# Root of the first two layer norms' variances by a power on POOL, products of zeros ahead on PE, eye copies on ACT, and new call orders

## The chip, the cores and the metric

The kernel runs on the 8 cores of one Trainium2 chip. Every core runs the same program on its own eighth of the batch (8 of 64 sequences); the cores exchange nothing. The metric is the device time of the slowest core in microseconds.

## The reference

Two layers over x of shape (64, 64, 256), float32. Layer 0 is cross attention with 32 query heads on 8 key heads (head width 8), a residual and a layer norm. Layer 1 is an RWKV block: layer norm, token shift, a five-fold mix with tanh, decay, a scan over the 64 tokens, a norm per head, a gate, a projection with residual, then a layer norm and a feed-forward with residual.

```python
scores = einsum('bkgld,bksd->bkgls', x @ Wq + bq, ctx @ Wk + bk) * scale + mask
x = LN(softmax(scores) @ (ctx @ Wv + bv) @ Wo + bo + x) * gamma + beta     # variance + 1e-6
xn = LN(x) * ln1_w + ln1_b;  sx = shift(xn) - xn                           # variance + 1e-5
xxx = tanh((xn + sx * maa_x) @ maa_w1) @ maa_w2                            # five of them
x5 = xn + sx * (maa_stack + xxx)
w = exp(-exp(time_decay + tanh(x5[1] @ decay_w1) @ decay_w2))
r, k, v, g = x5[3] @ Wr.T, x5[0] @ Wk.T, x5[2] @ Wv.T, silu(x5[4] @ Wg.T)
for t: a = k v^T;  out = r . (u * a + s);  s = a + w * s
x = x + (headnorm(out) * gn_w + gn_b) * g @ Wo.T
xn2 = LN(x) * ln2_w + ln2_b;  xk, xr = xn2 + shifted * ffn_maa_k, ffn_maa_r
x = x + sigmoid(xr @ Wr.T) * (relu(xk @ Wk.T) ** 2 @ Wv.T)
```

## The kernel before

A core's 8 sequences are two groups of 4 (index i), each of 256 tokens; in token-major stages a group is two tiles of 128 tokens (index m). Each engine has a list of calls written out by hand, and every call waits for semaphores of its producers; an engine never changes the order of its list.

Loads. SP issues, in order, c(0), x(0), the early part of the constants (block-diagonal mask, ones, identity; semaphore cst_in), c(1), x(1), wo, the rest of the constants, and then the rows, xtok and the weights of layer 1. ACT issues wk, wq, vec and the two masks.

Start. POOL sets six areas to zero (zeros), and PE waits for that and for c and wk. PE makes k_proj, v_proj and q_proj; DVE copies the identity twice into the lower half of q2 (the eyes, L797), scales bq, and evicts k (k_ev, L578), builds the first key block (kbdf, L587) and evicts v (L599); ACT evicts q (q_ev L834, q_ev2 L842). POOL builds the other key blocks (kbdg, L1057).

Attention, per sequence b and half gp of the heads: qk on PE, max and subtraction on DVE (softmax, L608, L612), exp on ACT (L848), tr on PE, pt_ev on ACT (L854), pv on PE for numerator and denominator, rcpf on ACT (L862, L864), o_ev on DVE (L618). Then wo, residual0 (L625), and two layer norms: spread0 and spread1 (L631, L633) give mean and variance, rsqrt0 and rsqrt1 on ACT (L869, L871: exp(-0.5 ln(v + eps))) the root, ugf, x0f and normal1 (L648, L654, L659) apply them. All small functions go through the helper mm (L276) on PE, so PE's lines are told apart by tiles and shapes.

Layer 1: tr1 (L376), xn1f (L890), w1mm, xxxe/xxxp/xxxf (and xxg..) for tanh, w2mm, mixes and mixb, add_x on POOL (L1131, L1133), dec1, v1mm, k1mm, r1mm, gmm, dec2, wf; then, in four pairs d, vrep on PE, outer (L723) and scan (L732) on DVE, receivep (L1122) on POOL or receive (L737) on DVE; rk1f on POOL (L1115), rukmm, bonusf (L717), ggate (L712). acc sums over the state, attf, centerb/centerg, squareg, varg and rsqrtg make the norm per head, xhgf (L743) and gate (L750, L752) apply it; wo1, res2 (L756), spread2, normal2, tr2 (L526), xn2f, shift2, mixk/mixr (L770), fkmm, frmm, fvmm, rkf, outf and the store follow for each of the four tiles.

## Time and profile before

| what | us |
|---|---|
| median of 3 runs | 133.07 (132.2, 133.07, 133.48) |
| the profiled execution, its own time | 133.63 |
| its span, slowest core (7) | 131.8 |
| spans of cores 0 to 7 | 129.6, 128.7, 129.7, 129.8, 129.9, 130.5, 130.2, 131.8 |
| busy on core 7: PE, DVE, ACT, POOL | 114.6, 101.5, 77.1, 47.9 |

The profile is of one execution; its span runs from the first to the last instruction of a core, and the execution's own time is 1.83 us longer than the longest span. Busy time of PE is modelled from matmuls that overlap. A row of a timeline merges like instructions; what stands in brackets is the engine's idle time before it and who ended it. Cores start alike and differ by a few microseconds in what follows.

### The profile page before, as it was taken

What the parts mean: (1) busy time and instruction counts of PE and PEld (TensorE: products, weight loads), DVE (VectorE), ACT (ScalarE), POOL (GpSimd) and SP (SyncE); (2) the same over time, 40 slices, a digit from 0 to 9 for tenths busy, and PEclk for the clock granted to TensorE, in tenths of its full rate; (3) what the DMA queues carried; (4) which work ended last, traced back from release to release, by engine and by line L of the source; (5) the groups of instructions that cost most, each with busy time, mean ns of one, the idle gap of its engine ahead of it and who ended that gap; (6) DMA issues with size and microseconds to landing.
All of it is one profiled execution on the core that took longest, in us unless ns stands there. A gap on an engine that the chain in (4) does not pass through costs nothing.

```text
span 131.8 us, 2451 instructions; the slowest of 8 cores (128.7 to 131.8 us)
## 1 busy us (share of the span) xinstructions
PE 114.6 (87%) x888; PEld 73.4 (56%) x888; DVE 101.5 (77%) x200; ACT 77.1 (59%) x199; POOL 47.9 (36%) x51
## 2 busy tenths in 40 slices
PE   0399999999999989799799999989871989799990
PEld 0287354536467466578456865853420735586970
DVE  0062694897799783299949799999999996999762
ACT  0305236958668777968691873470557605958960
POOL 7009008960000000059187769991299300000000
PEclk9999999999999999999999999999997579999987
DMA  4999996000000000000000000000000000000013
GB/s 69 246 273 324 374 319 232 4 0 5 0 2 7 0 0 5 0 0 0 5 0 0 2 0 0 5 0 0 0 0 2 2 0 0 0 5 0 0 53 107
DMA packets 3484, 6.73 MB, mean 51 GB/s; under 512 B 1040, under 2 KB 1936, under 8 KB 3216
## 3 DMA queue, kind: packets, MB, share of 16 engines
q1 hardware_dynamic: 2880, 6.00, 14.1%
q10 hardware_dynamic: 592, 0.58, 1.6%
q8 instruction: 7, 0.11, 0.4%
q14 instruction: 5, 0.04, 0.1%
HBM read 6.05 MB, written 0.52 MB: 50 GB/s over the span
## 4 chain that ended last, share of the span: by engine, by line
PE 55%; DVE 28%; issue 9%; DMA 4%; ACT 3%; DVEq 0%
PE bank L276 47%; DVE wide L732 10%; PE bank L341 7%; DMA w_sb<-w 4%; DVE mid L700 3%; DVE wide L723 3%; DVE stat L631 1%; DVE mid L743 1%; DVE mid L707 1%; DVE small L717 1%; PE bank L376 1%; DVE mid L770 1%; DVE wide L737 1%; DVE mid L659 1%; PE bank L526 1%
## 5 line engine op out<-in xcount | busy, mean ns | idle before, releaser
L276 PE MATMUL bank<-mid,w_sb 128*128 128x256 f32 (+3 forms) x160 | 27.9, 356 | 0.7 <-ACT mid L923 0.2
L276 PEld LDWEIGHTS bank<-mid,w_sb 128*128 128x128 f32 (+2 forms) x160 | 21.6, 184 | 7.1 <-issue 2.8
L1133 POOL TENSOR_TENSOR mid<-mid,xn 128x512 f32<-128x512 f32 x8 | 9.8, 1234 | 31.4 <-DVE mid L700 31.1
L732 DVE TENSOR_TENSOR_SCAN wide<-bank,wide 128x512 f32<-128x512 f32 x16 | 18.4, 1203 | 0.1
L1122 POOL TENSOR_TENSOR wide<-small,wide 128x1024 f32<-128x1024 f32 x6 | 14.0, 2357 | 6.2 <-DVE wide L732 6.2
L276 PE MATMUL bank<-wide 128*64 128x512 f32 x64 | 16.1, 608 | 0.0
L608 DVE TENSOR_REDUCE mx<-bank 128x8 f32<-128x512 f32 x16 | 11.0, 685 | 5.2 <-PE bank L276 5.0
L276 PE MATMUL bank<-small,cst 32*128 32x512 f32 (+1 forms) x40 | 12.1, 590 | 1.7 <-DVE wide L723 0.7
L854 ACT COPY wide<-bank 128x512 f32<-128x512 f32 x16 | 9.4, 585 | 7.2 <-PE bank L341 7.1
L276 PE MATMUL bank<-w_sb,mid 128*128 128x256 f32 x48 | 13.0, 419 | 0.1
L276 PE MATMUL bank<-small,w_sb 128*128 128x256 f32 (+1 forms) x24 | 8.1, 490 | 5.6 <-DMA w_sb<-w 5.6
L612 DVE TENSOR_TENSOR wide<-bank,mx 128x512 f32<-128x512 f32 x16 | 11.1, 692 | 1.1
L848 ACT ACTIVATE wide<-wide 128x512 f32<-128x512 f32 x16 | 9.7, 629 | 3.9 <-DVE wide L612 3.9
L1057 POOL TENSOR_TENSOR wide<-small,cst 128x512 f32<-128x512 f32 x6 | 6.4, 1098 | 13.8 <-DVE small L578 13.8
L276 PEld LDWEIGHTS bank<-w_sb,mid 128*128 128x128 f32 x48 | 9.4, 207 | 2.8 <-DVE mid L752 1.2
L341 PEld LDWEIGHTS bank<-cst,wide 128*128 128x128 f32 x64 | 6.9, 140 | 6.8 <-ACT wide L848 4.1
L341 PE MATMUL bank<-cst,wide 128*128 128x128 f32 x64 | 10.1, 283 | 0.0
L723 DVE TENSOR_TENSOR wide<-small,bank 128x1008 f32<-128x1008 f32 x8 | 9.6, 1196 | 0.2
L276 PEld LDWEIGHTS bank<-small,w_sb 128*128 128x128 f32 (+1 forms) x24 | 5.0, 223 | 8.2 <-issue 7.3
L276 PE MATMUL bank<-wide,cst 128*32 128x128 f32 (+1 forms) x160 | 8.8, 338 | 0.0
L869 ACT ACTIVATE stat<-stat,eps 128x1 f32<-128x1 f32 x12 | 3.6, 299 | 7.4 <-DVE stat L633 7.2
L276 PE MATMUL bank<-w_sb,small 128*64 128x64 f32 (+1 forms) x80 | 7.4, 294 | 0.0
(100 smaller groups left out, 191.9 us busy)
## 6 DMA issues: line engine op xcount, KB each, us to landing
w_sb<-w SPq DMA_DIRECT2D x1, 1536.0 KB, 13.6
w_sb<-w SPq DMA_DIRECT2D x1, 1120.0 KB, 11.2
small<-cT SPq DMA_DIRECT2D x2, 256.0 KB, 5.9
small<-xT SPq DMA_DIRECT2D x2, 256.0 KB, 6.8
xb<-xtok SPq DMA_DIRECT2D x2, 256.0 KB, 9.2
out<-mid SPq DMA_DIRECT2D x4, 128.0 KB, 1.7
rowv_sb<-rowv SPq DMA_DIRECT2D x1, 384.0 KB, 8.8
cst<-consts SPq DMA_DIRECT2D x1, 344.0 KB, 9.9
```

Of the source, the lines that this page charges most:

```text
L276: return nc.tensor.matmul(out, lhsT, rhs, start=start, stop=stop, skip_group_check=True)
L341: last = nc.tensor.transpose(T[i]["bank"][2][:, p * P:(p + 1) * P], T[i]["prob"][b % 2][:, at:at + P], C["ident"])
L608: v.tensor_reduce(m, sc, AXX, ALU.max).then_inc(S["mx"], 1)
L612: v.tensor_tensor(t["prob"][b % 2][:, gp * GROUP:(gp + 1) * GROUP].rearrange("p (k s) -> p k s", k=KV), sc, m.unsqueeze(2).broadcast_to([P ...
L700: v.scalar_tensor_tensor(half(T[i]["mix"][n], c), half(T[i]["bank"][(k + 1) % 4][:, :], c), V(f"maa{n}", c), half(T[i]["sx1"], c), ALU.add ...
L723: v.tensor_tensor(columns(T[i]["a"], d)[:, :, :, 1:L], for_both_columns(T[i]["k1"])[:, :, :, 0:L - 1], columns(T[i]["vrep"][:, :], 0)[:, : ...
L732: v.tensor_tensor_scan(column(T[i]["a"], j), T[i]["bank"][0][:, :], column(T[i]["a"], j), 0.0, ALU.mult, ALU.add).then_inc(S["s"], 1)
L848: s.activation(probs, probs, ACT.Exp).then_inc(S["exp"], 1)
L854: s.copy(T[i]["probT"][b % 2][:, gp * GROUP:(gp + 1) * GROUP], T[i]["bank"][2][:, :]).then_inc(S["pt_ev"], 1)
L1057: g.tensor_tensor(T[i]["kbd"][:, b * GROUP:(b + 1) * GROUP].rearrange("p (k s) -> p k s", k=KV), T[i]["kT"][:, b * L:(b + 1) * L].unsqueez ...
L1122: g.tensor_tensor(a, for_both_columns(T[i]["r1"]), a, ALU.mult).then_inc(S["rsp"], 1)
L1133: g.tensor_tensor(seqs(T[i]["mix"][n]), seqs(T[i]["mix"][n]), now(T[i]["xn1"][:, :]), ALU.add)\
```

## The change

- The root of the variances of the first two norms (rsqrt0 and rsqrt1, four pairs each of ACT instructions) becomes root0 and root1 on POOL: an addition of eps and a power of -0.5, both on 128x1. The third norm and the norm per head stay on ACT.
- PE makes five products of zeros (warm) from the first area that POOL clears, before it waits for the rest.
- The two copies of the identity go from DVE to ACT (eye).
- The load of the early constants goes from SP's third place to ACT's fourth, that of wq from ACT's second place to SP's third.
- All four call lists are written anew. The diff, its lists cut to the lines that are spoken of:

```diff
 
             load_c(0)
             load_x(0)
-            sp.dma_start(cst[:, 0:EARLY], consts[:, 0:EARLY]).then_inc(S["cst_in"], 16)
+            load_w0(AT["wq"], AT["wo"], "wq_in")
             load_c(1)
             load_x(1)
             load_w0(AT["wo"], AT["wo"] + W0_COLS["wo"], "wo_in")
...
-            pe.wait_ge(S["zeros"], 1)
-            k_proj(0); v_proj(0); q_proj(0); v_proj(1); qk(0, 0, 0); qk(0, 0, 1); k_proj(1); qk(0, 1, 0)
-            tr(0, 0, 0); qk(0, 1, 1); q_proj(1); tr(0, 0, 1); qk(0, 2, 0); qk(0, 2, 1); tr(0, 1, 0); pv(0, 0)
...
-            pv(1, 2); tr(1, 3, 1); pv(1, 3); w2mm(0, 0); w2mm(0, 1); w2mm(0, 2); w2mm(0, 3); wo(1, 0); wo(1, 1)
-            w2mm(0, 4); dec1(0); v1mm(0); k1mm(0); r1mm(0); tr1(1, 0); tr1(1, 1); dec2(0); vrep(0, 0); w1mm(1)
...
-            vrep(0, 3); dec1(1); rukmm(0); k1mm(1); r1mm(1); dec2(1); vrep(1, 0); gmm(1); vrep(1, 1); acc(0, 0)
-            acc(0, 1); centerb(0, 0); centerb(0, 1); centerg(0, 0); varg(0, 0); vrep(1, 2); centerg(0, 1)
-            vrep(1, 3); rukmm(1); varg(0, 1); wo1(0, 0); centerb(1, 0); centerb(1, 1); acc(1, 0); acc(1, 1)
-            wo1(0, 1); tr2(0, 0); centerg(1, 0); centerg(1, 1); varg(1, 0); varg(1, 1); tr2(0, 1); fkmm(0, 0)
...
+            def warm(i, n):
+
+                pe.wait_ge(S["warm"], 1)
+                for _ in range(n):
+                    mm(T[i]["bank"][3][:, 0:TOK], T[i]["xgd"][:, 0:P], T[i]["xgd"])
+                pe.wait_ge(S["zeros"], 1)
+
+            warm(0, 5); k_proj(0); v_proj(0); q_proj(0); v_proj(1); q_proj(1); qk(0, 0, 0); k_proj(1)
+            qk(0, 0, 1); qk(0, 1, 0); tr(0, 0, 0); qk(0, 1, 1); tr(0, 0, 1); qk(0, 2, 0); tr(0, 1, 0)
...
+            tr(1, 1, 1); qk(1, 3, 0); tr(1, 2, 0); qk(1, 3, 1); tr1(0, 0); tr1(0, 1); pv(1, 1); tr(1, 2, 1)
+            w1mm(0); tr(1, 3, 0); pv(1, 2); tr(1, 3, 1); w2mm(0, 0); w2mm(0, 1); w2mm(0, 2); w2mm(0, 3)
+            pv(1, 3); w2mm(0, 4); wo(1, 0); dec1(0); wo(1, 1); v1mm(0); k1mm(0); r1mm(0); tr1(1, 0); tr1(1, 1)
+            dec2(0); vrep(0, 0); w1mm(1); vrep(0, 1); gmm(0); w2mm(1, 0); w2mm(1, 1); vrep(0, 2); w2mm(1, 2)
+            w2mm(1, 3); w2mm(1, 4); v1mm(1); vrep(0, 3); dec1(1); k1mm(1); r1mm(1); dec2(1); vrep(1, 0)
+            rukmm(0); gmm(1); vrep(1, 1); acc(0, 0); vrep(1, 2); acc(0, 1); vrep(1, 3); centerb(0, 0)
+            centerg(0, 0); centerb(0, 1); rukmm(1); varg(0, 0); centerg(0, 1); varg(0, 1); centerb(1, 0)
+            acc(1, 0); acc(1, 1); wo1(0, 0); wo1(0, 1); centerg(1, 0); centerb(1, 1); tr2(0, 0); centerg(1, 1)
+            varg(1, 0); varg(1, 1); fkmm(0, 0); tr2(0, 1); wo1(1, 0); wo1(1, 1); frmm(0, 0); fvmm(0, 0)
+            tr2(1, 0); tr2(1, 1); frmm(0, 1); fkmm(0, 1); fkmm(1, 0); fkmm(1, 1); frmm(1, 0); frmm(1, 1)
+            fvmm(0, 1); fvmm(1, 0); fvmm(1, 1)
...
             def kbdf(i, b=0):
-
-
+                if i == 0:
+                    dve.wait_ge(S["cst_in"], 16)
                 dve.wait_ge(S["k_ev"], i + 1)
                 dve.wait_ge(D["m_in"][i], 16)
                 k3 = [P, KV, L]
...
             v.memset(ones[:, :], 1.0).then_inc(S["ready"], 1)
-            dve.wait_ge(S["cst_in"], 16)
-            for i in range(GROUPS):
-                v.tensor_copy(T[i]["q2"][64:P, :].rearrange("p (g t) -> p g t", t=L),
-                              C["ident"][64:P, 64:P].unsqueeze(1).broadcast_to([64, 4 * NB, L]))\
-                    .then_inc(S["eyes"], 1)
             dve.wait_ge(S["vec_in"], 16)
             v.tensor_scalar(bqs[:, :], vec_sb[:, 0:2], SCALE, None, ALU.mult).then_inc(S["bqs"], 1)
             dve.wait_ge(S["wk_in"], 16)
             dve.wait_ge(S["zeros"], 1)
-            k_ev(0); kbdf(0, 0); v_ev(0); softmax(0, 0, 0); softmax(0, 0, 1); softmax(0, 1, 0)
...
-            softmax(1, 3, 1); o_ev(1, 1); xxgp(0); xxxp(0); shift1(0); o_ev(1, 2); o_ev(1, 3); mixes(0, 0)
-            mixes(0, 1); residual0(1, 0); mixes(0, 2); add_x0(0); spread0(1, 0); residual0(1, 1); decp(0)
...
-            outer(0, 3); decp(1); scan(0, 2); scan(0, 3); outer(1, 0); bonusf(0); receive(0, 3); outer(1, 1)
-            scan(1, 0); scan(1, 1); outer(1, 2); gatep(1); scan(1, 2); xhgf(0, 0); ggate(1); outer(1, 3)
-            xhgf(0, 1); gate(0, 0); scan(1, 3); bonusf(1); receive(1, 3); res2(0, 0); gate(0, 1); spread2(0, 0)
...
+            v_ev(0); k_ev(0); kbdf(0, 0); v_ev(1); softmax(0, 0, 0); softmax(0, 0, 1); softmax(0, 1, 0)
...
+            softmax(1, 3, 1); shift1(0); o_ev(1, 1); xxxp(0); o_ev(1, 2); xxgp(0); mixes(0, 0); mixes(0, 1)
+            mixes(0, 2); o_ev(1, 3); add_x0(0); residual0(1, 0); spread0(1, 0); decp(0); ugf(1, 0); x0f(1, 0)
+            residual0(1, 1); spread0(1, 1); spread1(1, 0); ugf(1, 1); x0f(1, 1); spread1(1, 1); normal1(1, 0)
+            normal1(1, 1); outer(0, 0); scan(0, 0); xxxp(1); shift1(1); outer(0, 1); gatep(0); xxgp(1)
+            mixes(1, 0); mixes(1, 1); add_x0(1); mixes(1, 2); outer(0, 2); scan(0, 1); ggate(0); decp(1)
+            outer(0, 3); scan(0, 2); scan(0, 3); outer(1, 0); bonusf(0); receive(0, 3); outer(1, 1); scan(1, 0)
+            gatep(1); outer(1, 2); scan(1, 1); ggate(1); outer(1, 3); scan(1, 2); scan(1, 3); bonusf(1)
+            receive(1, 3); xhgf(0, 0); gate(0, 0); xhgf(0, 1); gate(0, 1); res2(0, 0); spread2(0, 0)
...
+            normal2(0, 1); gate(1, 0); gate(1, 1); mixr(0, 0); res2(1, 0); spread2(1, 0); res2(1, 1)
+            spread2(1, 1); normal2(1, 0); shift2(0, 1); normal2(1, 1); mixr(0, 1); mixk(0, 1); rgatep(0, 0)
+            shift2(1, 0); mixk(1, 0); shift2(1, 1); mixk(1, 1); mixr(1, 0); rkf(0, 0); mixr(1, 1); outf(0, 0)
+            rgatep(0, 1); rgatep(1, 0); rkf(0, 1); rgatep(1, 1); outf(0, 1); rkf(1, 0); outf(1, 0); rkf(1, 1)
             outf(1, 1)
...
         @block.scalar
@@ -841,6 +844,12 @@
                     rows = slice(64 * h, 64 * h + 64)
                     s.activation(T[i]["q2"][0:64, (2 + h) * TOK:(3 + h) * TOK], T[i]["bank"][3][rows, 0:TOK],
                                  ACT.Identity, bias=bqs[rows, 1:2], scale=SCALE).then_inc(S["q_ev2"], 1)
+
+            def eye(i):
+
+                act.wait_ge(S["cst_in"], 16)
+                s.copy(T[i]["q2"][64:P, :].rearrange("p (g t) -> p g t", t=L),
+                       C["ident"][64:P, 64:P].unsqueeze(1).broadcast_to([64, 4 * NB, L])).then_inc(S["eyes"], 1)
 
...
-            def rsqrt0(i, m):
-                rsqrt_of(i, m, 0, 0, "mv0", "rstd0")
-
-            def rsqrt1(i, m):
-                rsqrt_of(i, m, 1, 1, "mv1", "rstd1")
-
...
             act.dma_start(w0_sb[:, 0:AT["wq"]], w0[:, 0:AT["wq"]]).then_inc(S["wk_in"], 16)
-            act.dma_start(w0_sb[:, AT["wq"]:AT["wo"]], w0[:, AT["wq"]:AT["wo"]]).then_inc(S["wq_in"], 16)
             act.dma_start(vec_sb[:, :], vec).then_inc(S["vec_in"], 16)
-            for i in range(GROUPS):
-                act.dma_start(T[i]["kT"][64:P, :], mask[i]).then_inc(D["m_in"][i], 16)
+            act.dma_start(T[0]["kT"][64:P, :], mask[0]).then_inc(D["m_in"][0], 16)
+            act.dma_start(cst[:, 0:EARLY], consts[:, 0:EARLY]).then_inc(S["cst_in"], 16)
+            act.dma_start(T[1]["kT"][64:P, :], mask[1]).then_inc(D["m_in"][1], 16)
 
             s.preload_act_table_set("natural_log_exp_and_others")
             act.wait_ge(S["bqs"], 1)
             act.wait_ge(S["ready"], 1)
-            q_ev(0); q_ev2(0); expo(0, 0, 0); expo(0, 0, 1); pt_ev(0, 0, 0); pt_ev(0, 0, 1); expo(0, 1, 0)
...
-            rcpf(1, 1); xxxe(0); pt_ev(1, 3, 0); xxge(0); rcpf(1, 2); pt_ev(1, 3, 1); xxxf(0); rcpf(1, 3)
-            xxgf(0); mixb(0, 3); mixb(0, 4); dece(0); rsqrt0(1, 0); decf(0); rsqrt0(1, 1); v1f(0); k1f(0)
-            rsqrt1(1, 0); rsqrt1(1, 1); r1f(0); xn1f(1, 0); xn1f(1, 1); wf(0); xxxe(1); xxge(1); xxxf(1); ge(0)
-            xxgf(1); mixb(1, 3); gatef(0); dece(1); mixb(1, 4); v1f(1); decf(1); r1f(1); k1f(1); wf(1)
-            attf(0, 0); attf(0, 1); squareg(0, 0); ge(1); gatew(0); gatef(1); rsqrtg(0, 0); squareg(0, 1)
...
+            eye(0); q_ev(0); eye(1); q_ev2(0); q_ev(1); q_ev2(1); expo(0, 0, 0); expo(0, 0, 1); pt_ev(0, 0, 0)
+            expo(0, 1, 0); pt_ev(0, 0, 1); pt_ev(0, 1, 0); expo(0, 1, 1); expo(0, 2, 0); pt_ev(0, 1, 1)
...
+            expo(1, 2, 0); pt_ev(1, 1, 1); rcpf(1, 0); expo(1, 2, 1); pt_ev(1, 2, 0); xn1f(0, 0); xn1f(0, 1)
+            pt_ev(1, 2, 1); rcpf(1, 1); expo(1, 3, 0); expo(1, 3, 1); xxge(0); xxxe(0); pt_ev(1, 3, 0); xxxf(0)
+            rcpf(1, 2); pt_ev(1, 3, 1); xxgf(0); rcpf(1, 3); mixb(0, 3); dece(0); v1f(0); decf(0); mixb(0, 4)
+            k1f(0); r1f(0); xn1f(1, 0); xn1f(1, 1); wf(0); xxge(1); xxxe(1); xxxf(1); ge(0); xxgf(1); gatef(0)
+            mixb(1, 3); mixb(1, 4); dece(1); v1f(1); decf(1); k1f(1); r1f(1); wf(1); ge(1); attf(0, 0)
+            gatef(1); gatew(0); gatew(1); attf(0, 1); squareg(0, 0); squareg(0, 1); rsqrtg(0, 0); rsqrtg(0, 1)
+            attf(1, 0); rsqrt2(0, 0); attf(1, 1); squareg(1, 0); xn2f(0, 0); squareg(1, 1); rsqrt2(0, 1)
+            rsqrtg(1, 0); rsqrtg(1, 1); xn2f(0, 1); kkf(0, 0); rsqrt2(1, 0); rsqrt2(1, 1); rexp(0, 0)
+            xn2f(1, 0); xn2f(1, 1); rgatef(0, 0); kkf(0, 1); rexp(0, 1); kkf(1, 0); kkf(1, 1); rexp(1, 0)
...
                 pool.wait_ge(S["vec_in"], 16)
                 fold(W["w1"], "w1", w1f, "maax", "w1f", "w1g")
+
+            def root(i, m, n, k, after, done):
+
+                rstd = rstds(T[i], n)[:, m:m + 1]
+                pool.wait_ge(S[after], 2 * i + m + 1)
+                g.tensor_tensor(rstd, moments(T[i], n)[:, 2 * m + 1:2 * m + 2], eps[:, k:k + 1], ALU.add).then_inc(S[done], 1)
+                pool.wait_ge(S[done], 4 * i + 2 * m + 1)
+                g.tensor_tensor(rstd, rstd, eps[:, 2:3], ALU.pow).then_inc(S[done], 1)
+
+            def root0(i, m):
+                root(i, m, 0, 0, "mv0", "rstd0")
+
+            def root1(i, m):
+                root(i, m, 1, 1, "mv1", "rstd1")
 
...
             for i in range(GROUPS):
-                g.memset(T[i]["xgd"], 0.0)
+                last = g.memset(T[i]["xgd"], 0.0)
+                if i == 0:
+                    last.then_inc(S["warm"], 1)
                 g.memset(T[i]["decd"], 0.0)
                 last = g.memset(T[i]["vbd"], 0.0)
             last.then_inc(S["zeros"], 1)
             pool.wait_ge(S["ready"], 1)
             pool.wait_ge(S["cst_in"], 16)
-            kbdg(0, 1); kbdg(0, 2); kbdg(0, 3); kbdg(1, 1); kbdg(1, 2); kbdg(1, 3); row1f(0); xbf(0); row1f(1)
-            w1fold(0); xbf(1); add_x(0, 1); restf(0); add_x(0, 2); add_x(0, 3); rk1f(0); e0f(0); s8uf(0)
-            restf(1); e0f(1); add_x(0, 4); receivep(0, 0); add_x(1, 1); add_x(1, 2); add_x(1, 3); add_x(1, 4)
-            receivep(0, 1); receivep(0, 2); receivep(1, 0); rk1f(1); row2f(0); row2f(1); receivep(1, 1)
-            receivep(1, 2)
+            kbdg(0, 1); row1f(0); s8uf(0); kbdg(0, 2); kbdg(0, 3); kbdg(1, 1); w1fold(0); kbdg(1, 2); xbf(0)
+            xbf(1); row1f(1); kbdg(1, 3); root0(0, 0); root0(0, 1); root1(0, 0); root1(0, 1); add_x(0, 1)
+            add_x(0, 2); root0(1, 0); add_x(0, 3); root0(1, 1); restf(0); root1(1, 0); root1(1, 1); e0f(0)
+            rk1f(0); restf(1); add_x(0, 4); add_x(1, 1); add_x(1, 2); add_x(1, 3); e0f(1); receivep(0, 0)
+            add_x(1, 4); receivep(0, 1); rk1f(1); row2f(0); row2f(1); receivep(0, 2); receivep(1, 0)
+            receivep(1, 1); receivep(1, 2)
 
```

## Rows read from the trace of the kernel before

**Rows 1.** Spans of the cores.

```profile
core 5: 130.5 us, clock 0.974
...
core 7: 131.8 us, clock 0.965
```

**Rows 2.** DVE's timeline (start, us, engine, line, operation): first softmax, cores 7, 5.

```profile
14.30 0.69 DVE L608 TENSOR_REDUCE mx<-bank 128x8 f32<-128x512 f32 x1 [3.47 <-PE bank L276]
...
13.42 0.69 DVE L608 TENSOR_REDUCE mx<-bank 128x8 f32<-128x512 f32 x1 [0.75 <-PE bank L276]
```

**Rows 3.** PE's timeline at the start, core 7 (as below unless said).

```profile
5.56 1.51 PE L276 MATMUL bank<-small,w_sb 128*64 128x256 f32 x3 [5.56 <-DMA w_sb<-w]
...
9.13 3.18 PE L276 MATMUL bank<-small,w_sb 128*128 128x256 f32 x8
...
12.24 1.15 PE L276 MATMUL bank<-w_sb,small 128*64 128x64 f32 x32
...
13.22 1.89 PE L276 MATMUL bank<-wide 128*64 128x512 f32 x8
...
18.38 1.99 PE L276 MATMUL bank<-small,w_sb 128*128 128x256 f32 x8
```

**Rows 4.** SP's timeline: issue of x of group 1.

```profile
2.58 0.43 SPq L234 DMA_DIRECT2D small<-xT  x1
```

**Rows 5.** DMA issues, us to landing: x of group 1, cores 7, 5.

```profile
small<-xT SPq DMA_DIRECT2D x1, 256.0 KB, 8.0
...
small<-xT SPq DMA_DIRECT2D x1, 256.0 KB, 9.0
```

**Rows 6.** DVE's timeline: eye copies on core 7, then on core 5.

```profile
7.71 1.30 DVE L797 COPY wide<-cst 64x1024 f32<-64x1024 f32 x2 [6.78 <-DMA cst<-consts]
...
9.56 1.29 DVE L797 COPY wide<-cst 64x1024 f32<-64x1024 f32 x2 [8.63 <-DMA cst<-consts]
```

**Rows 7.** Stretches: busy us (x) of PE, PEld, DVE, ACT, POOL; clock, DMA, GB/s.

```profile
47.00:53.00 6.00, 5.18 (x85) 3.79 (x82) 3.49 (x9) 4.82 (x13) 0.00 (x0) 1.00 0.01 3
...
53.00:60.00 7.00, 6.32 (x71) 4.84 (x72) 4.63 (x13) 5.63 (x18) 2.51 (x3) 1.00 0.00 0
...
60.00:66.00 6.00, 5.24 (x25) 3.96 (x23) 5.71 (x14) 4.33 (x15) 2.98 (x3) 1.00 0.01 3
...
100.00:107.00 7.00, 4.60 (x10) 3.15 (x10) 6.96 (x11) 3.70 (x9) 3.44 (x2) 0.52 0.01 2
```

**Rows 8.** ACT's timeline: first exponential; one root, in two steps.

```profile
15.75 0.63 ACT L848 ACTIVATE wide<-wide 128x512 f32<-128x512 f32 x1 [2.43 <-DVE wide L612]
...
64.72 0.30 ACT L869 ACTIVATE stat<-stat,eps 128x1 f32<-128x1 f32 x1 [1.07 <-DVE stat L633]
...
65.05 0.20 ACT L871 ACTIVATE stat<-stat 128x1 f32<-128x1 f32 x1
```

**Rows 9.** POOL's timeline: smallest product, the end of its idle time, a large product.

```profile
23.38 0.20 POOL L1050 TENSOR_TENSOR xn<-row,ones 128x8 f32<-128x8 f32 x1
...
57.49 1.18 POOL L1133 TENSOR_TENSOR mid<-mid,xn 128x512 f32<-128x512 f32 x1 [29.06 <-DVE mid L700]
...
60.47 1.27 POOL L1131 TENSOR_TENSOR mid<-mid 128x512 f32<-128x512 f32 x1
```

**Rows 10.** DVE's timeline: scans of group 1 and work of group 0 among them.

```profile
92.26 4.56 DVE L732 TENSOR_TENSOR_SCAN wide<-bank,wide 128x512 f32<-128x512 f32 x4
...
100.76 0.39 DVE L743 TENSOR_TENSOR mid<-bank,small 128x256 f32<-128x256 f32 x1
...
103.12 0.60 DVE L750 TENSOR_TENSOR mid<-mid 128x256 f32<-128x256 f32 x1
...
103.75 0.43 DVE L752 TENSOR_TENSOR mid<-mid 128x256 f32<-128x256 f32 x1
```

**Rows 11.** PE's timeline: rukmm(0), rukmm(1).

```profile
81.11 1.13 PE L276 MATMUL bank<-small,s8u 128*128 128x256 f32 x4
...
101.89 2.04 PE L276 MATMUL bank<-small,s8u 128*128 128x256 f32 x4 [2.79 <-DVE small L712]
```

More of the change, by code:

```diff
@@ L54 @@
     "wk_in", "vec_in", "wq_in", "cst_in", "wo_in", "cst2_in", "w1a_in", "w1b_in", "rows_in", "bqs", "ready", "eyes",
-    "zeros", "xb", "w1f", "w1g", "s8u",
+    "zeros", "warm", "xb", "w1f", "w1g", "s8u",
     "k_mm", "k_ev", "kbd", "kbdg", "q_mm", "q_ev", "q_ev2", "v_mm", "v_ev",
@@ new lines, in _ @@
+            softmax(0, 1, 1); softmax(0, 2, 0); k_ev(1); softmax(0, 2, 1); kbdf(1, 0); softmax(0, 3, 0)
+            o_ev(0, 0); softmax(0, 3, 1); softmax(1, 0, 0); softmax(1, 0, 1); o_ev(0, 1); softmax(1, 1, 0)
+            softmax(1, 1, 1); o_ev(0, 2); softmax(1, 2, 0); o_ev(0, 3); softmax(1, 2, 1); residual0(0, 0)
+            spread0(0, 0); residual0(0, 1); ugf(0, 0); spread0(0, 1); ugf(0, 1); x0f(0, 0); spread1(0, 0)
+            x0f(0, 1); spread1(0, 1); normal1(0, 0); normal1(0, 1); o_ev(1, 0); softmax(1, 3, 0)
```

41 lines of the change are left out of this document (10 added, 31 removed).

## Prediction

> **What bounds the kernel now.** I read the spans of the cores first: eight cores run the same program, the slowest sets the time [rows 1]. Beside them I put the moment at which VectorE's first softmax starts on two of them [rows 2]. Span minus that moment is 130.5 - 13.42 = 117.1 us on core 5 and 131.8 - 14.30 = 117.5 on core 7. So what lies behind the first softmax costs nearly the same on both, and the slowest core is the one that starts late. There are two questions: how early can the worst core start, and does the new order shorten the 117 us?
>
> The start, by PE's timeline on core 7 [rows 3]: PE's first product waits for the weights until 5.56. q_proj(0) then takes 3.18 us for eight instructions, while q_proj(1), the same eight, later takes 1.99. That is 0.40 against 0.25 each: most of the first eight ran at the lower of the clock's two levels, 1.2 instead of 2.4 GHz, after 5.5 us of idleness. The loads are the other limit: x of group 1 is issued at 2.58 us [rows 4] and lands 8.0 us later on core 7 (10.6), 9.0 later on core 5 (11.6) [rows 5]. The early constants have landed when VectorE's eye copies start, at 7.71 on core 7 and 9.56 on core 5 [rows 6].
>
> Then the table by stretches, to see where PE has holes [rows 7]. Attention is PE's; from 47 us there are holes of 0.82, 0.68 and 0.76 us in 47 to 53, 53 to 60 and 60 to 66, together 2.26. Later the scans make VectorE the bound: in 100 to 107 it is busy 6.96 of 7.00 us and PE 4.60, and PE's granted clock there is 0.52.
>
> **The change part by part.**
>
> Products of zeros. Five matmuls, ten instructions, start with the first memset of xgd and last 4.0 to 5.0 us at 0.40 to 0.50 each (twice the 0.25 of rows 3). From about 1 us on they end at 5 to 6, where the weights land at 5.56 [rows 3]; so they cost nothing, or 0.5 us at the worst. They should leave PE at its upper level early in the projections: 3.18 - 1.99 = 1.2 us of q_proj(0) on core 7 goes, and a like share of k_proj and v_proj.
>
> The loads. wq goes from second on ACT's queue to third on SP's, the constants from third on SP's to fourth on ACT's, vec from third to second. The bytes ahead of x of group 1 stay the same, so I leave its landing where it is. wq takes the constants' place and should land when they did, 7.7 on core 7 and 9.6 on core 5 [rows 6]; the constants about 1 us later than now. Eye, kbdf and POOL's kbdg wait for them, and so does every product with ident; all this is hidden as long as the scores wait for q_proj(1) anyway (next part). Without that cover it costs the microsecond. On POOL row1f(0) and s8uf(0) now stand ahead of kbdg(0, 2) and wait for loads issued behind x of group 1 (2.58 us); qk(0, 2) comes six products of PE behind the first scores, so this is hidden as long as those loads land before about 17 us, and costs their lateness beyond it.
>
> q_proj(1) now stands ahead of the first scores. Core 5: wq at 9.6, q_proj(0) 1.99 to 11.6, v_proj(1) 1.15 to 12.75, q_proj(1) 1.99 to 14.75 (x there since 11.6), and the first softmax 1.1 behind the start of the scores (13.22 to 14.30 in rows 3 and 2): 15.8, against 13.42. But 1.99 us of PE's work is then already done, and attention is bound by PE, so this counts as 13.85: 0.4 lost. Core 7 in the same way: 7.7, 9.7, 10.85, 12.85, 13.95, less 1.99 is 11.95 against 14.30: 2.3 won. So the worst core of this execution becomes one like core 5: 130.5 + 0.4 = 130.9 against 131.8, that is -0.9. Bounds: -2.3, if wq lands early on all cores, and +0.5, if the loads alone decide.
>
> Eyes on ACT. VectorE loses two copies, 1.30 us [rows 6], ahead of its first eviction. ACT gains two of 1024 columns; at 0.63 for 512 [rows 8] I take at most 1.26 each. ACT was idle 2.43 us ahead of that first exponential [rows 8], and q_proj gates it still; cost nothing, 0.1 us (2.52 - 2.43) if it is queued right behind.
>
> Root on POOL. On ACT a pair takes 0.30 + 0.20 us and 0.03 between them [rows 8]; eight pairs leave it, 4 us, but ACT is not the bound there. POOL's pair is an add and a power on 128x1; no row shows a power. Below: a product of 128x8 takes 0.20, so 0.4 a pair; above: one of 128x512 takes 1.27 [rows 9], so 1.5 with a cheap add. I take 0.7, by the small row, since the work is one column. Group 0's roots find POOL idle (29.06 us until 57.49), and PE has attention of group 1 to run meanwhile. Group 1's roots queue behind add_x(0,2) and add_x(0,3), the latter two steps of about 1.27: root0(1,1) can come 2.5 us late, and x0f, spread1, normal1 and tr1 stand behind it. PE runs wo, v1mm, k1mm and r1mm meanwhile (60 to 66, busy 5.24 of 6), so at 0.7 the roots fit. At 1.5 three of them on one path add 3 x 0.8 = 2.4 us.
>
> The order in the middle. w2mm(0,0) goes ahead of pv(1,3), and ACT makes xxx ahead of the last copy of pT, which aims at the holes of rows 7; but wo(1,0) now waits for o_ev(1,3), which moved behind the mixes, and w2mm(1,4) for xxgp(1), moved behind gatep(0). Between nothing and the 2.26 us of holes I take -0.3.
>
> The tail. xhgf(0,0), xhgf(0,1) and gate(0,0) leave VectorE's list among the scans of group 1: 0.39 + 0.39 + 0.60 + 0.43 = 1.8 us [rows 10], by which receive(1,3) and the sums acc(1) come earlier. In exchange wo1(0,0), four instructions as in rukmm's 1.13 [rows 11], stands behind acc(1,1) and group 0 loses its lead. -1.8 + 1.13 is -0.7, bounds -1.8 and +0.7; I take -0.5.
>
> Sum against this execution's 133.63 us (span 131.8 and 1.83 around it): -0.9 - 0.3 - 0.5 = -1.7, **131.9 us**. The median of the runs, 133.07, is 0.56 lower; if that is a lesser delay at the start, it is what the first term takes away, and 131.9 stands for it too. The forecast's own range is 130.6 to 133.2. About 1%, 1.33 us, is what a measurement of this kernel can tell from no change.
>
> **The rivals.**
>
> One, slower: PE's lower clock moves into the tail. Now PE idles 2.79 us ahead of rukmm(1), which takes 2.04 us instead of rukmm(0)'s 1.13 [rows 11]; a mean of 0.52 over 7 us is 6.7 us at half clock, and it ends where the tail begins, under cover of VectorE. In the new order PE has little from ggate(1) to bonusf(1), over 4.56 us of scans [rows 10]: rukmm(1), two varg and one centerg. If the clock falls there, the tail starts slow: a product loses 0.45 of its slow time (1 - 1.13/2.04), so half of the 6.7 us costs 1.5 and all of it 3.0: 133.4 to 134.9, say 134.3. It decides from 1.2 us on, that is with 2.7 us of slow tail. Against it: in the new list each vrep waits for VectorE, so the clock may fall before rukmm(1) and be back by the tail. The Trainium skill (TensorE: Matmul & The Clock Gate, section "Why this matters for your kernels") warns of PE idle gaps between bursts of matmuls; the 2.04 us agree.
>
> Two: the root on POOL is dear. At 1.5 a pair 131.9 + 2.4 = 134.3. For it: the queue behind add_x. Against: one column. A pause at the first root would act in the same way on group 0, for as long as it outlasts PE's cover. The Trainium skill, GPSIMD Engine Reference, section 2.1, has such a pause, about 6 us of code loading at the first call of a freshly loaded kernel; by the page the time would be near 136, and no run here shows it yet.
>
> Three, nothing gained at the start: the worst core has late loads, +0.4 on the median in place of -0.9: 133.07 + 0.4 - 0.3 - 0.5 = 132.7.
>
> Four, better: wq lands early everywhere, -2.3 in place of -0.9: 130.5.
>
> **How the numbers follow.** Forecast 0.42, one 0.25, two 0.09 (the pause 0.02 of it), three 0.14, four 0.10. Faster by over 1% (below 131.7): 0.45 of the forecast, all of four, a fifth of three: 0.33 rounded up. Slower by over 1% (above 134.4): nearly half of one and of two, and 0.1 for what reading two lists against each other overlooks: 0.25. Within: 0.42. The range 130.0 to 134.9 leaves out a tenth at either end.
>
> **What would show it.** Right: products of zeros from about 1 us; q_proj(0) near 2.0 us on every core; span minus first softmax near 117.3 - 2.0 - 0.8 = 114.5; a POOL pair under 1 us; normal1(1,1) not waiting for POOL; granted clock 1.00 in the first 5 us behind receive(1,3). Wrong: q_proj(1) waiting for x far past 12 us; a pause before the first root; the slow stretch overlapping acc(1).

## The result, and the profile after

The changed kernel takes 136.5 us (median; 135.66 to 136.61) against 132.71 for the kernel before, measured beside it: a ratio of 1.028, 95% interval 1.021 to 1.036. It is slower by 3.8 us, and the forecast was 131.9, within 130.0 to 134.9. Further on, ratios go by undisturbed runs alone; b_pool_roots had too few of them for one, and the profile of b_warm is of a disturbed run.

The spans of the changed kernel's cores, beside [rows 1]:

```profile
core 2: 134.8 us, clock 0.962
core 3: 132.4 us, clock 0.987
...
core 7: 130.9 us, clock 1.000
```

Before, the slowest core was the one that started late. Now the spans follow the mean granted clock: core 7, which kept it at 1.00 throughout, is 3.9 us faster than core 2 and about level with core 5 before.

Four moments of VectorE's timeline cut every core's span into five stages: the start of the first softmax, the end of bn_aggr in spread0(1,0) (there mean and variance of group 1's first tile are ready for the root), the start of scan(0,0), the end of the last scan. The table, lowest to highest over the eight cores of each profiled execution, in us, serves the experiments too:

| kernel | first softmax | to bn_aggr | to scan(0,0) | scans | to the end |
|---|---|---|---|---|---|
| before | 11.6-14.3 | 45.5 | 10.3 | 36.3 | 24.9-25.4 |
| after | 13.7-14.8 | 43.7-43.8 | 11.8-13.9 | 34.8-36.6 | 26.4-28.4 |
| a_wait_rk1 | 13.8-15.2 | 43.7-44.2 | 10.9 | 34.8 | 26.4-28.2 |
| a_keep_mid | 13.9-15.2 | 43.7-44.3 | 11.8 | 34.8 | 26.4-28.1 |
| a_act_roots | 13.5-15.0 | 45.5-47.4 | 11.9-13.2 | 34.8-36.9 | 26.5-28.3 |
| b_pool_roots | 12.1-13.2 | 46.0 | 13.3-15.3 | 36.3-38.8 | 24.9-25.0 |
| a_wait_keep | 13.9-15.1 | 43.7-44.4 | 10.9 | 34.8 | 26.5-28.2 |
| a_tail_old | 14.2-14.8 | 43.7-44.1 | 11.8-13.5 | 45.6-47.8 | 24.9-26.6 |
| a_tail2 | 13.8-15.0 | 43.7-44.3 | 10.9 | 38.3-39.9 | 24.9-25.4 |
| a_mix1 | 12.8-13.6 | 45.1 | 10.9 | 34.8 | 26.5-28.3 |
| b_warm | 11.8-13.2 | 45.5 | 10.3 | 36.3 | 24.9-26.9 |
| a_best | 13.5-14.9 | 43.7-44.0 | 9.1 | 36.7 | 26.4-26.6 |
| b_best | 11.9-12.7 | 45.5 | 9.2 | 41.9-43.7 | 25.4-26.4 |
| a_best2 | 14.0-14.9 | 43.7-44.4 | 9.1 | 36.2-37.9 | 28.0-28.4 |

For the slowest cores, 2 after against 7 before, the stages differ by +0.3, -1.8, +3.4, -0.1 and +1.1, together the 2.9 us between the spans (the times of the two executions, 136.61 and 133.63, differ by 3.0). So the loss is in the third stage and in the last. The third, by core 2's timeline (start, us, engine, line, operation; in brackets the idle time ahead of it):

```profile
58.43 0.19 POOL L1111 TENSOR_TENSOR stat<-stat,eps 128x1 f32<-128x1 f32 x1 [0.55 <-DVE stat L640]
58.69 0.60 POOL L1113 TENSOR_TENSOR stat<-stat,eps 128x1 f32<-128x1 f32 x1
59.27 1.27 POOL L1147 TENSOR_TENSOR mid<-mid 128x512 f32<-128x512 f32 x1
59.33 1.48 DVE L661 SCALAR_TENSOR_TENSOR x<-mid,stat,rowv_sb 128x256 f32<-128x256 f32 x1 [0.44 <-POOL stat L1113]
...
62.84 0.48 DVE L661 SCALAR_TENSOR_TENSOR x<-mid,stat,rowv_sb 128x256 f32<-128x256 f32 x1
...
64.04 0.41 DVE L666 TENSOR_SCALAR mid<-x,stat 128x256 f32<-128x256 f32 x1
...
64.91 1.26 POOL L1131 TENSOR_TENSOR small<-small 128x512 f32<-128x512 f32 x1
64.94 1.39 DVE L666 TENSOR_SCALAR mid<-x,stat 128x256 f32<-128x256 f32 x1 [0.49 <-POOL stat L1113]
...
66.38 0.48 PE L376 MATMUL bank<-cst,mid 128*128 128x128 f32 x2 [1.43 <-DVE mid L666]
...
66.65 1.92 PE L276 MATMUL bank<-mid,w_sb 128*128 128x256 f32 x4
...
68.50 2.08 PE L276 MATMUL bank<-small,cst 32*128 32x512 f32 x4
...
70.69 1.21 DVE L730 TENSOR_TENSOR wide<-small,bank 128x1008 f32<-128x1008 f32 x1 [4.37 <-PE bank L276]
```

Read the pairs. x0f(1,0) (L661) takes 1.48 us beside POOL's add_x(0,3), x0f(1,1) 0.48 with POOL on other work. normal1(1,0) (L666) takes 0.41, normal1(1,1) 1.39 beside rk1f(0) (L1131), and it ends 0.2 us behind that product. The two start together because one event frees both: the last root, for which VectorE waits and behind which rk1f(0) is queued on POOL. PE then idles 1.43 us ahead of tr1(1,1), its clock falls to the lower of its two levels, and dec2(0) and vrep(0,0) take 1.92 and 2.08 us (1.03 and 1.13 where it stays up); outer(0,0) waits for them. The same by stretches (columns as in [rows 7]):

```profile
60.00:66.00 6.00, 4.47 (x21) 3.42 (x19) 5.20 (x12) 4.43 (x11) 5.56 (x11) 1.00 0.00 1
66.00:73.00 7.00, 6.62 (x16) 3.84 (x17) 2.50 (x3) 2.24 (x5) 2.86 (x4) 0.55 0.00 0
```

Cores 0, 1, 2 and 4 have this fall, and their third stage is 13.3 to 13.9 us; the other four 11.8. Those on which the clock falls at 105 to 107 us (3, 5, 6, and 1, which has it in both places) pay at the end. Core 3's timeline there:

```profile
101.22 1.13 PE L276 MATMUL bank<-mid,cst 128*128 128x256 f32 x4 [1.23 <-ACT mid L1000]
...
104.96 1.00 PE L276 MATMUL bank<-small,cst 128*128 128x256 f32 x2 [1.42 <-DVE small L724]
...
105.89 3.26 PE L276 MATMUL bank<-wide,cst 128*32 128x512 f32 x16
...
109.08 1.99 PE L276 MATMUL bank<-w_sb,mid 128*128 128x256 f32 x8
...
110.24 0.42 DVE L763 TENSOR_TENSOR mid<-bank,x 128x256 f32<-128x256 f32 x1 [1.56 <-PE bank L276]
```

After holes of 1.23 and 1.42 us acc(1) takes 3.26 us (1.92 on core 7, after holes of the same length), and res2(0,0) waits 1.56 us; that is the step from 26.5 to 28.1 in the last column. The start, on core 2, answers [rows 3] and [rows 6]:

```profile
1.10 4.43 PE L276 MATMUL bank<-mid 128*128 128x256 f32 x10 [1.10 <-POOL mid L1154]
...
8.61 1.97 PE L276 MATMUL bank<-small,w_sb 128*128 128x256 f32 x8 [1.13 <-DMA w_sb<-w]
...
10.71 1.04 ACT L851 COPY wide<-cst 64x1024 f32<-64x1024 f32 x1 [6.04 <-DMA cst<-consts]
...
11.58 2.00 PE L276 MATMUL bank<-small,w_sb 128*128 128x256 f32 x8
...
14.63 0.69 DVE L615 TENSOR_REDUCE mx<-bank 128x8 f32<-128x512 f32 x1 [2.33 <-PE bank L276]
```

### The profile page after: what moved, and what is told of

Its sections match the earlier page's. It is cut to its first block, busy times and chain, and to the rows that moved or that the text cites. A ratio compares the mean times of both kernels' runs of the same rounds, so it can differ in the third digit from the quotient of the medians.

```text
span 134.8 us, 2472 instructions; the slowest of 8 cores (130.9 to 134.8 us)
## 1 busy us (share of the span) xinstructions
PE 119.2 (88%) x898; PEld 76.0 (56%) x898; DVE 101.3 (75%) x199; ACT 76.0 (56%) x185; POOL 55.1 (41%) x67
## 3 DMA queue, kind: packets, MB, share of 16 engines
q1 hardware_dynamic: 2880, 6.17, 15.8%
## 4 chain that ended last, share of the span: by engine, by line
DVE 36%; PE 35%; ACT 9%; issue 8%; DMA 6%; POOL 2%; ACTq 1%; DVEq 0%
PE bank L276 28%; DVE wide L739 9%; DMA cst<-consts 6%; PE bank L341 5%; DVE wide L730 4%; DVE stat L638 3%; DVE mid L707 3%; DVE wide L744 2%; DVE mid L666 2%; ACT wide L851 2%; ACT wide L845 1%; ACT wide L837 1%; POOL stat L1113 1%; DVE x L661 1%; DVE stat L640 1%
## 5 line engine op out<-in xcount | busy, mean ns | idle before, releaser
L276 PE MATMUL bank<-mid,w_sb 128*128 128x256 f32 (+3 forms) x160 | 28.3, 362 | 2.4 <-ACT mid L926 1.6
L276 PEld LDWEIGHTS bank<-mid,w_sb 128*128 128x128 f32 (+2 forms) x160 | 22.1, 187 | 8.1 <-issue 2.9
L276 PE MATMUL bank<-small,cst 32*128 32x512 f32 (+1 forms) x40 | 14.5, 675 | 3.0 <-DVE wide L730 1.6
L276 PE MATMUL bank<-wide 128*64 128x512 f32 x64 | 16.8, 612 | 0.0
L1138 POOL TENSOR_TENSOR wide<-small,wide 128x1024 f32<-128x1024 f32 x6 | 14.2, 2372 | 3.8 <-DVE wide L739 3.8
L276 PE MATMUL bank<-w_sb,mid 128*128 128x256 f32 x48 | 11.5, 386 | 0.2 <-DVE mid L759 0.2
L276 PEld LDWEIGHTS bank<-w_sb,mid 128*128 128x128 f32 x48 | 8.7, 190 | 2.7 <-DVE mid L759 1.4
L276 PEld LDWEIGHTS bank<-small,cst 32*128 32x128 f32 (+1 forms) x40 | 4.8, 210 | 8.1 <-DVE wide L730 3.4
L276 PE MATMUL bank<-small,w_sb 128*128 128x256 f32 (+1 forms) x24 | 6.1, 389 | 1.1 <-DMA w_sb<-w 1.1
L276 PE MATMUL bank<-w_sb,small 128*64 128x64 f32 (+1 forms) x80 | 6.7, 259 | 0.1
L1111 POOL TENSOR_TENSOR stat<-stat,eps 128x1 f32<-128x1 f32 x8 | 1.9, 240 | 11.1 <-DVE stat L640 10.9
## 6 DMA issues: line engine op xcount, KB each, us to landing
w_sb<-w SPq DMA_DIRECT2D x1, 1536.0 KB, 14.8
```

Source lines behind the costliest of these rows:

```text
L276: return nc.tensor.matmul(out, lhsT, rhs, start=start, stop=stop, skip_group_check=True)
L1138: g.tensor_tensor(a, for_both_columns(T[i]["r1"]), a, ALU.mult).then_inc(S["rsp"], 1)
```

## The experiments

**The third stage.** Theory: POOL's product stretches VectorE's normal1(1,1), and the hole that follows lets PE's clock fall. Rivals: the root itself is dear; the tail is what costs. The first kernel takes the collision away, the second only fills the hole (keep: products of 128x256 zeros).

```diff
 def rk1f(i):
+    if i == 0:
+        pool.wait_ge(S["xh1"], 4)
```

> The changed kernel with one wait more on POOL: its product rk1f(0) starts only when VectorE's normal1(1,1) has ended. Collision theory (a VectorE operation that runs beside a POOL product of two tensors stretches to the product's end; TensorE then idles and its clock falls at 66 us): normal1(1,1) back from 1.39 us to about 0.4, the idle time ahead of tr1(1,1) from 1.43 to below 0.6, the clock at 1.00 from 66 to 73 us on all cores, the stretch from bn_aggr of spread0(1,0) to scan(0,0) down from 13.4 to 14.1 us to about 11.2 to 12.0, and the time 136.5 - 2 = 134.5 us. Root theory (the pair of add and power is what costs): normal1(1,1) still has to wait for its root, that stretch stays at 13.4 to 14, time 136.5 us. Tail theory (the clock that falls behind acc(1) in the tail costs the most): less than 0.5 us gained, as a core whose clock doesn't fall at 66 lets it fall at 105 us instead.

```diff
-tr1(1, 0); tr1(1, 1)
+tr1(1, 0); keep(3); tr1(1, 1)
```

> The changed kernel with three products of zeros more on TensorE (128 rows by 256 columns, into a bank that is overwritten later) between tr1(1,0) and tr1(1,1), where TensorE idles 1.43 us. The output doesn't change. Collision theory with the clock as what costs: normal1(1,1) still takes 1.39 us, but the clock stays at 1.00 from 66 to 73 us; dec2, vrep(0,0) and w1mm(1) at full rate give 1.4 to 2.0 us back on cores 0, 1, 2 and 4: 135.0 us. If the delay itself is what costs and not the clock: 136.5 us, the stretch to scan(0,0) stays at 13.4 us or more. Tail theory: 136.5 us, with the clock falling at 105 us on more cores.

a_wait_rk1: 134.22 us, ratio 1.012 [1.004, 1.019], 2.3 us below the changed kernel. Core 2's timeline:

```profile
64.45 0.41 DVE L666 TENSOR_SCALAR mid<-x,stat 128x256 f32<-128x256 f32 x1 [0.49 <-POOL stat L1113]
...
64.92 0.44 PE L376 MATMUL bank<-cst,mid 128*128 128x128 f32 x2 [0.46 <-DVE mid L666]
64.94 1.27 POOL L1133 TENSOR_TENSOR small<-small 128x512 f32<-128x512 f32 x1 [0.47 <-DVE mid L666]
...
66.15 1.13 PE L276 MATMUL bank<-small,cst 32*128 32x512 f32 x4
67.39 1.21 DVE L730 TENSOR_TENSOR wide<-small,bank 128x1008 f32<-128x1008 f32 x1 [2.54 <-PE bank L276]
```

One wait on POOL gives normal1(1,1) its 0.41 us back, and the third stage is 10.87 us on every core, whose clock is 1.00 there. a_keep_mid: 135.02 us, 1.018 [1.012, 1.025]. There normal1(1,1) stays stretched and the stage at 11.85, but the clock stays up too:

```profile
64.19 1.46 PE L276 MATMUL bank<-mid 128*128 128x256 f32 x6
64.32 1.27 POOL L1136 TENSOR_TENSOR small<-small 128x512 f32<-128x512 f32 x1
64.34 1.39 DVE L671 TENSOR_SCALAR mid<-x,stat 128x256 f32<-128x256 f32 x1 [0.48 <-POOL stat L1118]
...
66.07 1.03 PE L276 MATMUL bank<-mid,w_sb 128*128 128x256 f32 x4
67.03 1.13 PE L276 MATMUL bank<-small,cst 32*128 32x512 f32 x4
```

So the collision costs 11.85 - 10.87 = 0.98 us by itself, and the clock that falls behind it 1.5 us of the time (136.5 - 135.02; 1.3 by the ratios), near the lower end of the 1.4 to 2.0 expected. The rest of the way to before's 10.33, 0.54 us, has x0f(1,0)'s stretch in it, which stayed (1.49 us in a_wait_rk1), and the waits for the root; no run takes these apart.

**The root.** Back on ACT in the changed order, and alone on POOL in the order of before:

```diff
 # a_act_roots, ACT's list
-expo(1, 2, 1); pt_ev(1, 2, 0); xn1f(0, 0)
+expo(1, 2, 1); rsqrt0(0, 0); pt_ev(1, 2, 0); rsqrt0(0, 1); rsqrt1(0, 0); rsqrt1(0, 1); xn1f(0, 0)
-v1f(0); decf(0); mixb(0, 4); k1f(0); r1f(0)
+v1f(0); rsqrt0(1, 0); decf(0); rsqrt0(1, 1); mixb(0, 4); k1f(0); rsqrt1(1, 0); rsqrt1(1, 1); r1f(0)
```

> The changed kernel with its eight roots back on ACT (logarithm and exponential, between ACT's evictions), everything else of the change kept. Root theory: the stretch from bn_aggr of spread0(1,0) to scan(0,0) goes back to 10.5 us on all cores and the time to 136.5 - 3 = 133.5 us. Collision theory: the roots no longer stand behind add_x(0,3), but rk1f(0) still starts where r1f(0) ends, beside VectorE's normal1 of group 1 or its first product; a part of the 3 us comes back, 134.5 us. Tail theory: at most 0.5 us, 136 us.

```diff
 # b_pool_roots, POOL's list (ACT's eight roots go)
-xbf(1); add_x(0, 1); restf(0); add_x(0, 2); add_x(0, 3); rk1f(0)
+xbf(1); root0(0, 0); root0(0, 1); root1(0, 0); root1(0, 1); add_x(0, 1); restf(0); add_x(0, 2)
+root0(1, 0); add_x(0, 3); root0(1, 1); root1(1, 0); root1(1, 1); rk1f(0)
```

> The kernel before with its eight roots moved from ACT to POOL (add and power, put where the change has them between add_x(0,1), add_x(0,2) and add_x(0,3)) and nothing else changed. Root theory (the pair on POOL is dear by itself or by its place in POOL's queue): the stretch from bn_aggr of spread0(1,0) to scan(0,0) 2 to 3 us longer than before's 10.3, time 134.5 to 135.5 us. Collision theory: the roots are cheap, and VectorE's x0f and normal1 of group 1 stretch only where a POOL product of two tensors runs beside them: 0 to 1.5 us longer, 132.3 to 133.8 us.

a_act_roots: 139.6 us, 1.052 [1.044, 1.060], 3 us slower than the changed kernel where the root theory had it 3 us faster; the collision theory's 134.5 and the tail theory's 136 were missed too. VectorE's waits on core 1, ahead of x0f(0,0) and x0f(1,0):

```profile
44.06 0.48 DVE L661 SCALAR_TENSOR_TENSOR x<-mid,stat,rowv_sb 128x256 f32<-128x256 f32 x1 [2.08 <-ACT stat L880]
...
63.62 0.48 DVE L661 SCALAR_TENSOR_TENSOR x<-mid,stat,rowv_sb 128x256 f32<-128x256 f32 x1 [2.07 <-ACT stat L880]
```

In the places where I put them the roots queue on ACT behind copies that wait for PE, over 2 us; on POOL x0f(1,0) waits 0.44. The collision with rk1f(0) is gone (the two normal1 take 0.96 us together), and yet the third stage is 11.87 us where the clock stays up, against 11.85 with the root on POOL. So in the changed order the root on POOL is no loss against these places on ACT; better ones were not tried. In before's order it is a loss: b_pool_roots took 139.98 us in its profiled execution (139.98 to 142.32 over six). Its core 7:

```profile
62.08 1.23 POOL L1146 TENSOR_TENSOR mid<-mid,xn 128x512 f32<-128x512 f32 x1
...
62.21 1.39 DVE L654 SCALAR_TENSOR_TENSOR x<-mid,stat,rowv_sb 128x256 f32<-128x256 f32 x1
...
64.31 0.49 DVE L654 SCALAR_TENSOR_TENSOR x<-mid,stat,rowv_sb 128x256 f32<-128x256 f32 x1 [0.71 <-POOL stat L1110]
...
67.07 1.26 POOL L1128 TENSOR_TENSOR small<-small 128x512 f32<-128x512 f32 x1
67.14 1.39 DVE L659 TENSOR_SCALAR mid<-x,stat 128x256 f32<-128x256 f32 x1 [0.44 <-POOL stat L1110]
68.58 0.69 PE L376 MATMUL bank<-cst,mid 128*128 128x128 f32 x2 [1.39 <-DVE mid L659]
```

Both collisions again, x0f(1,0) beside the second step of add_x(0,3) and normal1(1,1) beside rk1f(0), and x0f(1,1) waits 0.71 us for a root that is queued behind add_x(0,3). The stage is 13.3 us on core 6, where the clock stays up there, and 14.4 to 15.3 on the others, where it falls at 67 to 69 us; core 6 spans 132.7 us, they 136.5 to 138.2. On core 6 the stage is 3.0 us longer than before's 10.3, the upper end of the root theory's 2 to 3 and twice the most that the collision theory had: its stretches add 0.9 and 1.0 us, and its waits for roots are 0.71, 0.41 and 0.44. Neither theory had the time so dear: 7.6 us above the 132.38 measured for before beside it. Between core 6 and the others, 3.5 to 4.5 us in the third stage and the scans came with the clock.

**The tail.** First the holes filled (fill: products of 128x256), on top of a_wait_rk1; then before's order, in two cuts.

```diff
-rukmm(1); varg(0, 0); centerg(0, 1); varg(0, 1); centerb(1, 0)
+rukmm(1); fill(2); varg(0, 0); centerg(0, 1); varg(0, 1); fill(3); centerb(1, 0)
```

> The changed kernel with the wait on POOL ahead of rk1f(0) (134.22 us in the run before this) and five products more on TensorE in the tail, whose results are overwritten: two behind rukmm(1), three ahead of centerb(1,0), 128 rows by 256 columns each, in idle times of 1.23 and 1.43 us. The output doesn't change. Clock theory (the fall at 104 to 109 us is what the tail of some cores pays 1.6 us for): clock 1.00 from 98 us to the end, the time from the last scan's end to the end 26.5 us on all eight cores instead of 28.1 on three of them, and 134.2 - 0.8 to 1.5 = 132.7 to 133.4 us. If the tail's length doesn't hang on the clock: 134.2 us, or some 0.5 us more for the products.

a_wait_keep: 133.73 us, 1.008 [1.003, 1.012]. Core 3 again:

```profile
103.55 1.46 PE L276 MATMUL bank<-s8u,cst 128*128 128x256 f32 x6
105.13 0.70 PE L276 MATMUL bank<-small,cst 128*128 128x256 f32 x2
105.76 1.92 PE L276 MATMUL bank<-wide,cst 128*32 128x512 f32 x16
107.62 1.13 PE L276 MATMUL bank<-w_sb,mid 128*128 128x256 f32 x4
```

acc(1) takes 1.92 us instead of 3.26, and seven cores end in 26.5 to 26.6 us. The eighth, core 4, had its clock fall at 96, still among the scans; the filling products came late there and pushed acc(1) to 107.56, so they cost what they were to save (28.2). Filling is no free cure. The stages bear the clock theory out; the gain, 0.5 us, is below the 0.8 to 1.5 expected, and the intervals of the two ratios don't tell it from none.

```diff
 # a_tail_old: before's order behind varg(0,1) on PE, outer(1,1) on VectorE, wf(1) on ACT, add_x(1,4) on POOL
-rk1f(1); row2f(0); row2f(1); receivep(0, 2); receivep(1, 0)
+receivep(0, 2); receivep(1, 0); rk1f(1); row2f(0); row2f(1)
```

> The changed kernel with the call order of the kernel before restored from the last third on: TensorE behind varg(0,1), VectorE behind outer(1,1), ACT behind wf(1), POOL behind add_x(1,4). Start, roots and middle stay as changed. Tail theory (the new tail order is what made it slower): end of the last scan to the end 24.9 to 25.4 us instead of 26.5 to 28.1, time 136.5 - 1.5 to 2.5 = 134 to 135 us. Collision theory (the time is lost ahead of scan(0,0)): scan(0,0) as late as in the changed kernel, the tail at most 0.5 us shorter: 136 us.

```diff
 # a_tail2: rk1f waits as above; before's order behind vrep(1,1) on PE, outer(1,1) on VectorE, wf(1) on ACT
```

> The changed kernel with the wait on POOL ahead of rk1f(0), and the call order of the kernel before from the last third on: TensorE behind vrep(1,1), VectorE behind outer(1,1), ACT behind wf(1); POOL's order stays that of the change, so that rk1f(1) comes early. Moved-work theory (taking xhgf and gate of group 0 out from between the last scans moved 1.5 us to behind them and saved nothing): from scan(0,0) to the last scan's end 36.3 us instead of 34.8, from there to the end 24.9 to 25.1 instead of 26.5, the sum 61.3 us as in the changed kernel without a fall of the clock. Clock theory: a fall of the clock comes while the scans still run, as in the kernel before, and costs nothing in the tail, so that no core has 28.1 us and the time is 134.2 - 0.5 to 1.5 us. If the new tail order did save its 0.5 us: the sum 61.8 us, and the time 134.2 us or more.

a_tail_old, 145.82 us (1.101), decides nothing: the cut lists wait for each other (on core 2 PE idles 3.83 us ahead of rukmm(1) for VectorE's ggate(1), POOL twice over 4.5 us for scans), and the scans stretch to 46 us. a_tail2, 136.5 us, 1.029 [1.021, 1.037], is 2.3 us slower than a_wait_rk1. Its scans take 38.3 us (39.7 and 39.9 on two cores whose clock falls at 93 to 95 us as well), not 36.3, and three rows of core 3's timeline say why:

```profile
91.33 2.35 POOL L1137 TENSOR_TENSOR wide<-small,wide 128x1024 f32<-128x1024 f32 x1
...
93.78 1.07 PE L276 MATMUL bank<-wide,cst 128*32 128x512 f32 x8 [1.80 <-issue]
...
98.69 1.21 DVE L729 TENSOR_TENSOR wide<-small,bank 128x1008 f32<-128x1008 f32 x1 [1.90 <-PE bank L276]
```

acc(0,1) starts where POOL's receivep(0,2) ends, 1.80 us late, since POOL's list was left as changed; vrep(1,2) is queued behind it, and outer(1,2) waits 1.90 us: the cut's own cost. Less this, scans and end are 38.3 - 1.9 + 24.9 = 61.3 us, as in a_wait_rk1 (34.8 + 26.5) and before (36.3 + 24.9 = 61.2). The same sum stands in the changed kernel without any cut: 34.8 + 26.5 = 61.3 on core 7. The new tail order saves nothing and loses nothing by itself. The second half of the clock theory shows too: on all cores of a_tail2 the clock falls between 100 and 104 us, while the scans still run, and their ends take 24.9 to 25.4.

**The start.** a_mix1 adds to a_wait_keep before's loads and q_proj(1)'s old place; b_warm is before with the products of zeros.

```diff
 # a_mix1: loads as before, and
-v_proj(1); q_proj(1); qk(0, 0, 0); k_proj(1); qk(0, 0, 1); qk(0, 1, 0); tr(0, 0, 0); qk(0, 1, 1)
+v_proj(1); qk(0, 0, 0); qk(0, 0, 1); k_proj(1); qk(0, 1, 0); tr(0, 0, 0); qk(0, 1, 1); q_proj(1)
 # b_warm
+warm(0, 5); k_proj(0)
```

> As a_wait_keep, and in addition the start of the kernel before in two things: the early part of the constants goes back to SP's queue ahead of group 1's context, with the weights of Q on ACT's queue, and q_proj(1) goes back behind qk(0,1,1). The products of zeros and the copies of the identity on ACT stay. Start theory (the new start makes the first scores late: 13.7 to 15.2 us against 11.6 to 14.3 before): first maximum of the softmax at 11.6 to 13.3 us on all cores, the bn_aggr of spread0(1,0) at 57.0 to 57.8 us instead of 57.6 to 59.4, time 1 us below a_wait_keep. If q_proj(1) ahead of the scores pays for itself (TensorE bounds the softmax stage): the stage from the first maximum to that bn_aggr 45.4 instead of 43.7 us, and the time within 0.4 us of a_wait_keep.

> The kernel before with the five products of zeros ahead of k_proj(0) and nothing else changed. If the lower clock at the start is on the path: q_proj(0) 2.0 us instead of 3.2 on the cores whose weights land late, the first maximum of the softmax there 1.2 us earlier, the slowest core 131.8 - 1 us, time 131.3 to 131.8 us. If the constants' copies and transfers bound the first scores anyway: the same time as before within 0.4 us, 132.3 us.

a_mix1: 134.02 us, 1.012 [1.005, 1.018], level with a_wait_keep. The first softmax comes some 1.4 us earlier (12.8 to 13.6), the next stage is 1.4 longer, and bn_aggr ends at 57.9 to 58.8 us as in a_wait_keep (57.6 to 58.8): q_proj(1) pays for itself, attention is PE's. b_warm: 1.003 [0.998, 1.008], no difference that can be told; its bn_aggr ends at 57.2 to 58.6 against 57.0 to 59.8, so the worst core of these two executions gains a microsecond, but the cores' ends vary by 2 us with the clock.

**A version that beats both?** In a_wait_rk1 scan(0,0) waits for vrep(0,0), which PE's list has behind group 1's transposes. So group 0's chain goes ahead:

```diff
 # a_best: a_wait_keep, fill(2) behind acc(0,1), and
-r1mm(0); tr1(1, 0); tr1(1, 1); dec2(0); vrep(0, 0); w1mm(1); vrep(0, 1)
+r1mm(0); dec2(0); vrep(0, 0); tr1(1, 0); tr1(1, 1); vrep(0, 1); w1mm(1)
-r1f(0); xn1f(1, 0); xn1f(1, 1); wf(0)
+r1f(0); wf(0); xn1f(1, 0); xn1f(1, 1)
-scan(0, 0); xxxp(1); shift1(1); outer(0, 1)
+scan(0, 0); outer(0, 1); shift1(1); xxxp(1); scan(0, 1)
 # b_best: these three and fill(2) in three places on before, with warm(0, 5)
 # a_best2: a_best, and on VectorE
-decp(1); outer(0, 3); scan(0, 2); scan(0, 3); outer(1, 0); bonusf(0); receive(0, 3); outer(1, 1); scan(1, 0)
+scan(0, 2); decp(1); outer(0, 3); scan(0, 3); receive(0, 3); outer(1, 0); bonusf(0); scan(1, 0); outer(1, 1)
```

> The changed kernel with the wait on POOL ahead of rk1f(0), group 0's chain to its first scan put ahead of group 1's norm (TensorE: dec2(0) and vrep(0,0) right behind r1mm(0), then tr1(1,0), tr1(1,1), vrep(0,1), w1mm(1); ACT: wf(0) ahead of xn1f(1,0); VectorE: outer(0,1), shift1(1), xxxp(1) and scan(0,1) right behind scan(0,0)), and products whose results are overwritten in three idle places of TensorE (two behind acc(0,1), two behind rukmm(1), three ahead of centerb(1,0)). The output doesn't change. Theory (scan(0,0) hangs on group 1's norm only by the order of calls, and VectorE is busy from there to the last scan): scan(0,0) at 66.8 us instead of 68.7, from scan(0,0) to the last scan's end still 34.8 us, 26.5 us behind it, spans 128 to 129 us, time 130.5 to 131.3 us, faster than both kernels. If group 1's chain is as late: VectorE idles up to 2 us between the scans and nothing is gained, 133 us.

> The kernel before (roots on ACT) with the products of zeros ahead of k_proj(0), the same regrouping ahead of its first scan (TensorE: dec2(0), vrep(0,0) behind r1mm(0), vrep(0,1) ahead of w1mm(1); ACT: wf(0) ahead of xn1f(1,0); VectorE: outer(0,1), shift1(1), xxxp(1), scan(0,1) behind scan(0,0)) and filling products (two behind acc(0,1), rukmm(1) and ahead of centerb(1,0) each). The output doesn't change. Theory: scan(0,0) 2.2 us earlier than in before, 36.3 us of scans and 24.9 us of tail as there, spans 127 to 128.5 us, time 130 to 130.8 us. If group 1's chain is as late: 132.4 us. If the roots on POOL were worth something by themselves in this place, it stays behind a_best by 0.5 us or more; if not, it is level with it or ahead.

> The kernel a_best with VectorE's order between the scans changed as well: scan(0,2) ahead of decp(1), where VectorE idled 1.95 us on ACT; receive(0,3) ahead of outer(1,0), scan(1,0) ahead of outer(1,1), scan(1,1) ahead of outer(1,2), scan(1,2) ahead of outer(1,3), so that the waits for TensorE's vrep and ACT's wf(1) are covered. The output doesn't change. Theory (VectorE's order of calls bounds this stage and nothing of group 1 gets later): from scan(0,0) to the last scan's end 34.8 us instead of a_best's 36.7, the rest as there (9.1 us ahead of it, 26.5 us behind it), spans of 128.5 to 129.5 us where the clock doesn't fall in the tail, time 131.5 to 132.2 us. If group 1's chain on TensorE and ACT is the bound by then: 36 to 36.7 us between the scans and 133.5 us.

None does. a_best: 133.81 us, 1.009 [1.006, 1.013]. scan(0,0) comes 1.8 us earlier, as expected, and 1.9 us go again between the scans, where VectorE waits for ACT's exponential of group 1 (core 4):

```profile
81.65 0.35 DVE L692 TENSOR_SCALAR mid<-mid 128x128 f32<-128x128 f32 x1 [1.95 <-ACT mid L977]
```

That points to group 1's chain through PE and ACT as the bound there. b_best, 139.58 us (1.052), is worse in the same place, with scans of 42 us and more, and not by that chain alone: on core 1 shift1(1) takes 2.04 us and gatep(1) 2.51 beside POOL's receivep (0.68 and 0.40 in a_best), and VectorE waits 3.05 us for PE in three places. a_best2, 134.69 us, 1.018 [1.015, 1.020], gains 0.5 of the 1.9 us in the scans and loses 1.7 at the end, also on core 0, where the clock doesn't fall: bonusf(1) is done at 104.51, but the filling products ahead of centerb(1,0) start at 104.98 and acc(1) at 106.80. One of its rows, of core 2, shows the collision in a new place, gatep(1) beside POOL's receivep, 0.40 us in a_best:

```profile
91.95 1.38 DVE L692 TENSOR_SCALAR small<-small 128x512 f32<-128x512 f32 x1
```

## Why the prediction was wrong

**The start, -0.9: held for the worst core, in good part by luck.** The products of zeros run from 1.10 us, q_proj(0) takes 1.97, and q_proj(1)'s credit is there: the first softmax comes at 13.7 to 14.8, the stage behind it is 1.7 shorter. By the end of bn_aggr the worst core is at 58.5 us against 59.8, -1.3, within -2.3 to +0.5. But that 59.8 is the one late core of one execution: the mean over the cores gains only 0.25, and a_wait_keep, with the same start, has 58.3 as before has. So rival three's outcome, nothing gained, is nearer to what the runs show. The single moves were off: q_proj(0) starts at 8.7 on core 5, not 9.6, the constants come 1.6 us later in the mean over the cores, not 1, and the worst first softmax is at 14.8, not 15.8.

**The root's 0.7 and "at 0.7 the roots fit": failed.** The pair's size was near: 0.19 + 0.60 us and a gap, 0.86 from start to end. What failed is the word "fit". I priced the root by its length and its queue, and did not ask what POOL does next to VectorE once the root is done. Both roots that mattered are followed at once by a POOL product of 1.27 us over tensors in SBUF, and the VectorE operation that the root sets free runs beside it: 0.48 becomes 1.48, 0.41 becomes 1.39. In the kernel before, the ACT roots kept r1f(0) (L985) back, and rk1f(0) (L1115) with it, until normal1 was done; and one collision was there already, ugf(1,0) and ugf(1,1) (L648) beside add_x(0,3), 2.28 us for the two, which took 0.51 and 0.47 after. Core 7 before:

```profile
61.06 2.28 DVE L648 SCALAR_TENSOR_TENSOR mid<-mid,stat,rowv_sb 128x256 f32<-128x256 f32 x2
...
65.29 0.94 DVE L659 TENSOR_SCALAR mid<-x,stat 128x256 f32<-128x256 f32 x2
...
65.69 0.57 ACT L985 COPY small<-bank 128x512 f32<-128x512 f32 x1
...
66.40 1.27 POOL L1115 TENSOR_TENSOR small<-small 128x512 f32<-128x512 f32 x1 [3.34 <-ACT small L985]
```

Nor did the pair's own length fit: VectorE waits 0.44 us for a root ahead of x0f(1,0) and 0.49 ahead of normal1(1,1), with nothing to do meanwhile. The Trainium skill, "SBUF — State Buffer", section "Who interferes with whom", has the rule: a VectorE instruction with two inputs in SBUF, or in a two-port mode, and a GpSimd one that reads SBUF use one shared pair of ports, and whoever comes second waits for the whole instruction. The trace agrees (1.39 us for 0.41, to just behind the end of the product), and outer(0,0), with one input in PSUM, keeps its 1.21 us beside POOL's products in a_wait_rk1.

**The middle, -0.3: failed, +1.5.** The third stage grew by 1.5 us even where the clock stayed up, and by 2.9 to 3.6 where it fell. An estimate from the rows above: two stretches of 1.0 us and 0.9 of waits came, ugf's 1.3 and 0.4 of decp(0) (0.58 before, 0.19 after) went, which is 1.2 of the 1.5. What the order itself was worth may stand in the second stage: with q_proj(1) in its old place (a_mix1) that is 45.15 us against 45.45 before, the -0.3 that was forecast, but no run has the order alone. One of my signs of being right, normal1(1,1) not waiting for POOL, failed too: 0.49 us.

**The tail, -0.5: failed, 0.** The 1.8 us of xhgf and gate left the scans, which are 1.5 shorter, and the tail grew by the same 1.5. I counted them as gone from the path, with wo1(0,0) on PE as the price. But they run on VectorE, which bounds both stages, so moving them behind receive(1,3) only moves them. Where the clock holds, PE is no price: on core 7 res2(0,0) follows gate at once.

**Rival one: its mechanism came true, and a second fall beside it.** The clock fell in the tail on four cores of the profiled execution, for 3.4 us each, at 1.6 to 1.9 us each; the working had 1.5 for half of 6.7 us. What no rival had is the fall at 66 us behind the collision's hole. On cores 0, 2 and 4 it lasts 6.8 us and costs 3.2 to 3.3: 1.4 to 2.0 in the third stage and 1.2 to 1.8 up to the last scan; by the same working all of 6.7 us was to cost 3.0. So core 2 against core 7 before: -1.4 up to bn_aggr, +1.5 for the longer third stage, +3.3 for the fall, -1.5 in the scans and +1.1 in the tail, which is +3.0.

**Rivals two to four.** A pair at 1.5 us is refuted. No pause came ahead of the first root, and so the Trainium skill's code loading (GPSIMD Engine Reference, section 2.1) does not show here: the first pair took 0.19 + 0.78 us. Rival three's cause, late loads, did not occur; rival four's early ones neither.

## What to carry to other kernels

When work moves to another engine, look at what stands behind it in that engine's queue: the event that frees the waiting engine also frees that next instruction, and the two run side by side. A hole of a microsecond on PE is priced at itself plus the slower products behind it, and it is the products behind it that decide where a fall of the clock hurts. Work that leaves one stage of a bounding engine has to leave the engine, or it comes back in the next stage.

## What was not expected of the hardware

PE's clock fell in different places on cores that run the same instructions. Cores 0, 2 and 4 had the long fall at 66 us and none in the tail; 3, 5 and 6 had the reverse; core 1 had 3.4 us in both places, and core 7 none in either. Cores 2 and 4 also had 3.4 us at 100 us, among the scans, where it cost nothing that can be seen: core 0, without it, lost as much as they did. Why a core has the one or the other was not tried. A 128x1 power on POOL takes 0.55 to 0.78 us beside 0.19 for the add.
